# Pairwise products on eight cores: the output as one row-major tensor instead of a contiguous region for each store

## The edit

The output tensor gets the shape (128, 32768) instead of one flat run of values. A store writes columns `a` to `z` of all 128 rows. The host reads the pieces back from the columns.

```diff
@@ block.scalar
             for n, (a, z) in enumerate(SPANS):
                 act.wait_ge(products_ready, n + 1)
-                place = out[a * P:z * P].rearrange("(p c) -> p c", p=P)
-                act.dma_start(place, products[:, a:z]).then_inc(stored, 16)
+                act.dma_start(out[:, a:z], products[:, a:z]).then_inc(stored, 16)
@@ kernel()
-    out = nc.dram_tensor("products", (P * spans[-1][1],), F32, kind="ExternalOutput").ap()
+    out = nc.dram_tensor("products", (P, spans[-1][1]), F32, kind="ExternalOutput").ap()
@@ on the host, after the run
-        flat = np.asarray(r["products"]).reshape(-1)
+        rows = np.asarray(r["products"]).reshape(P, -1)
         for (j, g0, g1), (a, z) in zip(PIECES, spans):
-            y[c, :, j, :, :, g0:g1] = (flat[a * P:z * P].reshape(2, ROWS, 2, g1 - g0, E)
+            y[c, :, j, :, :, g0:g1] = (rows[:, a:z].reshape(2, ROWS, 2, g1 - g0, E)
                                        .transpose(1, 2, 0, 3, 4))
```

## What the kernel has to compute

```python
# inputs_A, inputs_B: (512, 32, 64) f32; W: (32, 64, 64) f32
proj = jnp.einsum('bfe,fde->bfd', inputs_A, W)
p = proj[:, :, None, :] * inputs_B[:, None, :, :]
return p.reshape(B_, F_ * F_, E_)          # (512, 1024, 64) f32
```

## Where the time went without the edit

| what | before |
|---|---|
| time, median of 3 runs | 59.01 us |
| time of the profiled execution | 58.75 us |
| its span, slowest core (core 2) | 57.0 us |
| spans of the 8 cores | 56.4 to 57.0 us |
| VectorE busy | 35.4 us (62%) |
| TensorE busy | 6.8 us (12%) |
| DMA traffic | 18.35 MB in 2880 packets, mean 322 GB/s |
| written to memory | 16.78 MB |
| store queue, share of 16 engines | 82.3% |

### One profiled run, no edit

One profiled execution on the slowest core, in us unless ns is written; L12 is line 12 of the kernel. 1 busy time (PEld: TensorE's weight loads), 2 busy tenths in 40 slices (PEclk: granted clock), 3 DMA queues, 4 the chain that ended last, 5 costly groups with the idle time before them and its releaser, 6 DMA issues.

```text
span 57.0 us, 227 instructions; the slowest of 8 cores (56.4 to 57.0 us)
## 1 busy us (share of the span) xinstructions
PE 6.8 (12%) x80; PEld 6.2 (11%) x80; DVE 35.4 (62%) x17; POOL 1.7 (3%) x5
## 2 busy tenths in 40 slices
PE   0030060089980000000000000000000000000000
PEld 0020050089970000000000000000000000000000
DVE  0008089999999999999999999999910000000000
POOL 1000000900000000000000000000000000000000
DMA  0789988599999999999999999999999999999970
GB/s 0 215 254 225 243 312 335 233 385 437 403 357 334 362 380 334 374 351 357 339 345 345 368 357 362 368 339 351 362 322 374 368 351 368 345 339 345 362 276 6
DMA packets 2880, 18.35 MB, mean 322 GB/s; under 512 B 320, under 2 KB 320, under 8 KB 960
## 3 DMA queue, kind: packets, MB, share of 16 engines
q10 hardware_dynamic: 2448, 16.78, 82.3%
q1 hardware_dynamic: 432, 1.57, 10.3%
HBM read 1.57 MB, written 16.78 MB: 322 GB/s over the span
## 4 chain that ended last, share of the span: by engine, by line
DVE 56%; DMA 11%; DVEq 4%; SPq 1%; issue 0%
DVE products_sb L135 56%; DMA inputs_sb<-middle 11%; DVEq L50 4%; SPq L78 1%
## 5 line engine op out<-in xcount | busy, mean ns | idle before, releaser
L135 DVE TENSOR_TENSOR products_sb<-ps_proj,inputs_sb 128x2048 f32<-128x2048 f32 (+1 forms) x17 | 35.4, 2157 | 6.1 <-PE ps_proj L105 4.3
L121 PE MATMUL ps_proj<-inputs_sb,a_twice 64*128 64x64 f32 x48 | 5.4, 419 | 3.3 <-POOL a_twice L94 3.3
L121 PEld LDWEIGHTS ps_proj<-inputs_sb,a_twice 64*128 64x128 f32 x48 | 5.2, 328 | 3.5 <-POOL a_twice L94 3.5
L105 PE MATMUL ps_proj<-inputs_sb 64*64 64x64 f32 x32 | 1.4, 325 | 6.8 <-DMA inputs_sb<-head 3.7
L105 PEld LDWEIGHTS ps_proj<-inputs_sb 64*64 64x64 f32 x32 | 1.0, 213 | 7.0 <-DMA inputs_sb<-head 3.7
L94 POOL COPY a_twice<-inputs_sb 128x1536 f32<-128x1536 f32 x1 | 1.5, 1462 | 9.6 <-DMA inputs_sb<-far 9.6
L160 POOL MEMSET const-float32-0.0<- 128x1 f32 x1 | 0.1, 98 | 0.2 <-issue 0.2
L160 POOL MEMSET const-bfloat16-1.0<- 128x1 bf16 x1 | 0.1, 101 | 0.0
L160 POOL MEMSET const-uint8-127<- 128x1 uint8 x1 | 0.1, 101 | 0.0
L160 POOL MEMSET const-float32-1.0<- 128x1 f32 x1 | 0.1, 98 | 0.0
## 6 DMA issues: line engine op xcount, KB each, us to landing
products<-products_sb ACTq DMA_DIRECT2D x15, 1024.0 KB, 9.9
products<-products_sb ACTq DMA_DIRECT2D x2, 512.0 KB, 4.8
inputs_sb<-far SPq DMA_DIRECT2D x1, 768.0 KB, 8.4
inputs_sb<-middle SPq DMA_DIRECT2D x1, 448.0 KB, 6.1
inputs_sb<-head SPq DMA_DIRECT2D x1, 320.0 KB, 2.9
```

Of the source, the lines that this page charges most:

```text
L105: last = nc.tensor.matmul(ps_proj[half * ROWS:(half + 1) * ROWS, q, h, k * E:(k + 1) * E], aw[rows, 0:ROWS], aw[rows, ROWS:AW], start=True ...
L121: last = nc.tensor.matmul(ps_proj[:, q, h, k * E:(k + 1) * E], a_twice[rows, j - DOUBLED, :, :].rearrange("p o r -> p (o r)"), aw_sb[rows, ...
L135: nc.vector.tensor_tensor(products[:, a:z].rearrange("p (h g e) -> p h g e", h=2, e=E), proj.to_broadcast(shape), b.to_broadcast(shape), A ...
```

## A guess before measuring

The prediction took the saturated store stream to bound the kernel and added 0.8 us, about half of a 1.7 us bound for scattered runs: 59.0 + 0.8 = 59.8 us, range 58.7 to 62.8.

## On the chip

Slower: a run takes 0.79% more time than it did.

| what | before | after |
|---|---|---|
| time, median of 22 runs each | 58.72 us (58.25 to 59.31) | 59.14 us (58.80 to 59.44) |
| ratio after / before | | 1.0079, 95% interval 1.0059 to 1.0099 |
| time of the profiled execution | 58.75 us | 58.80 us |
| its span, slowest core | 57.0 us (core 2) | 57.0 us (core 6) |

The changed kernel is 0.8% slower. The two profiled executions are poor witnesses of that: the one before took 58.75 us, close to the median of 58.72, the one after 58.80 us, the lowest of its 22 times, and their spans are equal. So the pair can show what changed in kind, and the size has to come from the many runs.

What follows compares the result with a forecast made beforehand.

Steps and rivals of the forecast that it cites:

- the side: Direction forecast for the kernel's time: slower, chance 0.52, against 0.33 for within 0.3% and 0.15 for faster.
- What bounds the kernel: The store stream, at 352 to 362 GB/s from 15 us to the end; VectorE's 35.4 us can't hide its slowdown.
- the 408 GB/s from 12 to 15 us: Rate before the pure store stream, read as mixed stores and input loads, so memory rather than engines probably holds 355.
- a lower rate of the full stream: On 40 us of saturated stores, scattered runs lower memory efficiency: at most 4% or 1.7 us, about half expected, 0.8 us.
- The rival that was priced wrong: In the store stream, rows a power of two apart collide in memory: a fifth off 355 GB/s, 69 us; one in twenty.

## Afterwards

### Why the prediction was right on the side and wrong on the step

**Main cause of the measured outcome.** Rows exactly 128 KB apart make the core's 16 DMA engines unequal: in groups of four they fall behind each other, the fast groups stand idle at the end, and the stores end later although the stream moves as much as before until then (357.3 GB/s over 9 to 51 us in both traces, mean of the eight cores). The number that shows the cause is a pair: with 4 KB of padding behind each row, and nothing else changed, the time was 58.59 us beside 58.62 us of the kernel before (ratio 0.9996, 0.9968 to 1.0025), where the change itself gave 1.0079 (1.0059 to 1.0099).

**What bounds the kernel: right.** The prediction said that the store stream sets the end, that VectorE can't hide a loss of it, and that packets, bytes and DMAs stay as they are. In the trace after, packets and bytes are equal (2880, 18.35 MB), VectorE's busy time is 35.4 us in both, and nothing but stores runs after about 41 us. One reading beside it was wrong: the 408 GB/s from 12 to 15 us were taken for stores mixed with input loads, but on that core the last packet of an input load ended at 9.7 us, so stores alone ran at that rate.

**The step that failed: a lower rate of the full stream.** The prediction held that scattered runs lower the efficiency of the memory, took a bound of 4% from the scatter between short stretches (340 against 355 GB/s), halved it without a measured reason, and charged it to 40 us of saturated stores, 0.8 us. Scattered runs as such cost nothing: with rows 132 KB apart the ratio was 0.9996. And with rows 128 KB apart the rate hardly fell: it was 350 to 354 GB/s after 25 us, against 352 to 355 before. With all stores issued three times, into two further output tensors, it was 352 to 354 GB/s with rows 128 KB apart and 351 to 355 with contiguous regions, and still the first took 156.38 us and the second 154.21. The lost time lay in the end of the stream, where on the slowest core the share of busy engines fell to 0.76, 0.50 and 0.25 in steps, and the rate with it to 107 GB/s. The scatter between 2 us stretches was no price for anything, and that the time moved to the side that was forecast was luck. The loss measured 0.42 us between medians, 0.46 us by the ratio (0.0079 x 58.72), about half of the 0.8 us; those 0.8 us, added to a first median of 59.01 us where 22 runs gave 58.72, made a forecast of 59.8 us against 59.14.

**The rival that was priced wrong.** The prediction gave rows a power of two apart that collide in the memory one chance in twenty, at a fifth of the rate and 69 us. It had the right property of the layout, and the wrong consequence: no fifth of the rate, only unequal engines. The Trainium skill (DMA: Bandwidth & Descriptors, Latency and other measured facts) says that a few KB of padding restore the rate at large power-of-two pitches; the run with 4 KB of padding agrees in the cure, at a pitch of 128 KB, with the 0.9996 above.

**Why groups of four, and what was shown of it.** Rows 128 KB apart have 16 different places within 2 MB, and four neighbouring rows fill 512 KB, a quarter of it. With all stores issued three times, a core spent 4.42 us of its last 12 us at exactly 4, 8 or 12 packets in flight, where about 16 are with every engine at work (0.24 us at those counts with contiguous regions). Beginning each store a different number of 2 MB steps further down, which leaves every row's place within 2 MB alone, cured nothing (156.42 us, 3.78 us at those counts; with one set of stores 59.26 us, ratio 1.0128). Steps of 512 KB, which take the rows of every partition through all four quarters, gave 154.27 us and 0.35 us, though the rows of each store still lay 128 KB apart. So it is the place within 2 MB, the same in every store, that sets the engines apart. The Trainium skill (DMA: Bandwidth & Descriptors, The descriptor swizzle) says that in a 1 MiB transfer to 128 partitions an engine takes two blocks of four neighbouring partitions, 32 partitions apart. The trace names no engines, but its steps agree with that: if the stores here are split in that way, every fourth engine writes to the same quarter, which makes four groups of four.

A place that stays the same isn't enough by itself. With rows 132 KB apart a row's place within 2 MB also moves from store to store only by the columns, and yet nothing was lost (58.59 us, and 153.93 us with three sets); but there no two rows of a store share a place, while at 128 KB every sixteenth row does. The loss needed both, shared places and the same ones in every store. In the changed kernel itself the time at 4, 8 or 12 packets is 0.70 us, against 0.19 before and 0.18 with padding, so the same thing is at work with one set of stores.

**What stays open.** The moving by 512 KB was run with three sets only. Why one place is served faster than another wasn't shown. The profiled pair doesn't show the size of the loss: it differs by 0.05 us in time, and the idle time of the engines over the last 9 us of stores (9 us less the time of the packets divided by 16, mean of the eight cores) rose by 0.26 us (0.54 to 0.81). Three sets cost 2.17 us more, not three times 0.42 to 0.46; why the loss grew faster than the stream wasn't settled. One thing that works that way is seen in the trace: when some engines have run out, the others go faster (213 GB/s at a share of 0.50, more than half of the 352 at full share), so a small lag is partly made up for.

### What to carry to other kernels

When stores bound the end, look at how the DMA share falls there: a step to three quarters, one half and one quarter says that engines are unequal, which no mean rate shows. A row-major output with rows exactly 128 KB apart did that here, and no other power of two was run; 4 KB behind each row, or a contiguous region for each store, took it away. Repeating the stores makes a loss of 0.4 us readable in one trace.

### What the runs showed of the hardware that wasn't expected

Scattering 8 KB runs over 16 MB costs nothing by itself: with rows 132 KB apart the stores ran at the time of contiguous regions, with one set (58.59 against 58.62 us) and with three (153.93 against 154.21 us). And at the same total rate, 352 to 354 GB/s, the engines of one core drifted about 9 us apart over a stream that ended at 154 us (7.0 us as a mean of the cores, 1.5 us with contiguous regions), because of nothing but the addresses that they write to.
